# Sandwich block on eight cores: a rebuilt tail, centred output weights, and two hidden blocks left in f32

### What is the reference?

```python
def _layernorm(x, axis=-1, eps=1e-05):
    m = jnp.mean(x, axis=axis, keepdims=True)
    v = jnp.var(x, axis=axis, keepdims=True)
    return (x - m) / jnp.sqrt(v + eps)

# attention: 16 heads of 64, model width 128, causal
q = einsum('bsd,hed->bhse', x, wq)   # k and v alike
scores = einsum('bhse,bhte->bhst', q, k) / 8     # masked above the diagonal
heads = einsum('bhst,bhte->bhse', softmax(scores), v)
attn = concat(heads) @ wo.T
# ffn: hidden 384, int32 weights times 1/127
h = silu(x @ wg.T) * (x @ wu.T)
ffn = h @ wd.T

x = x + _layernorm(attn(_layernorm(x)))      # x: (4, 1024, 128) f32
x = x + _layernorm(ffn(_layernorm(x)))
```

### What was edited?

- The output weights are centred: VectorE sums each weight row over the output channels in one reduction over 128x1024 f32, GpSimd takes the mean off while it scales. y then has mean zero, so the mean of x + norm(y) is that of x. The reduction stands in VectorE's order ahead of slot 4 of head 3, and the first group of output weights moves in GpSimd's order from slot 3 of head 3 to slot 3 of head 4. Its scaling is one instruction per pair instead of one per group of two.
- In the tail the two halves are woven: statistics of both halves of y first, the sum's variance from fewer dependent steps, the sum made from x itself, all four norms of the sum on VectorE but the last, which is GpSimd's. ScalarE's pass that made x1 is gone.
- PE transposes both halves first, then runs all six gate/up blocks in a row; within a block both high products stand ahead of both low ones.
- The last two of six blocks of h are multiplied as f32 with f32 down weights: no high part, no low part. ScalarE makes the f32 weights with one more cast.

```diff
-OUTPUT_WEIGHTS = {("st", 3, 3): 0, ("st", 6, 2): 1, ("st", 9, 2): 2, ("st", 12, 2): 3}
+OUTPUT_WEIGHTS = {("st", 4, 3): 0, ("st", 6, 2): 1, ("st", 9, 2): 2, ("st", 12, 2): 3}
-H_LOW_DVE = 4
-H_LOW_POOL = [n for n in range(2 * HB) if n != H_LOW_DVE]
+X1_POOL = [3]
+H_WHOLE = [4, 5]
+H_LOW_DVE = []
+H_LOW_POOL = [n for n in range(2 * HB) if n not in H_LOW_DVE + H_WHOLE]
+OUTPUT_SUMS = ("st", 3, 4)
@@ TensorE
             def gate_up(m, hb):
 
                 n = m * HB + hb
-                if hb == 0:
-                    pe.wait_ge(x1T_lo_done, m + 1)
+                pe.wait_ge(x1T_hi_done, m + 1)
                 if n >= 4:
                     pe.wait_ge(h_done, n - 3)
-                for w in range(2):
-                    o, wf = ffn_bank(n)[:, w * TOK:(w + 1) * TOK], fT[:, w, hb * P:(hb + 1) * P]
-                    mm(o, wf, x1T_hi[:, m, :], start=True, stop=False)
-                    last = mm(o, wf, x1T_lo[:, m, :], start=False, stop=True)
+                parts = [(ffn_bank(n)[:, w * TOK:(w + 1) * TOK], fT[:, w, hb * P:(hb + 1) * P]) for w in range(2)]
+                for w, (o, wf) in enumerate(parts):
+                    mm(o, wf, x1T_hi[:, m, :], start=(w == 0), stop=False, skip_group_check=True)
+                pe.wait_ge(x1T_lo_done, m + 1)
+                for o, wf in parts:
+                    last = mm(o, wf, x1T_lo[:, m, :], start=False, stop=True, skip_group_check=True)
                 last.then_inc(gate_up_ready, 1)
@@ down(m)
+                    if n in H_WHOLE:
+                        pe.wait_ge(h_done, n + 1)
+                        pe.wait_ge(f_whole_made, 1)
+                        for c in range(2):
+                            last = mm(z_tok(m)[c], h_f[:, m, hb, c * P:(c + 1) * P], f_whole[:, hb * P:(hb + 1) * P],
+                                      start=(hb == 0), stop=(hb == HB - 1))
+                        continue
@@ order on TensorE
-            for m in range(2):
-                keep_warm(KEEP_WARM[2 * m])
-                x1_transposes(m)
-                keep_warm(KEEP_WARM[2 * m + 1])
-                for hb in range(HB):
-                    gate_up(m, hb)
+            keep_warm(17)
+            x1_transposes(0)
+            x1_transposes(1)
+            keep_warm(2)
+            gate_up(0, 0)
+            gate_up(0, 1)
+            gate_up(0, 2)
+            gate_up(1, 0)
+            gate_up(1, 1)
+            gate_up(1, 2)
             down(0)
             down(1)
@@ ScalarE
+                if f == 2:
+                    nc.scalar.copy(f_whole[:, :], f_int[:, 2, :]).then_inc(f_whole_made, 1)
...
-            x1_norm(0)
             x1T_high(0)
+            x1T_high(1)
             silu(0, 0)
-            x1_norm(1)
             silu(0, 1)
+            h_high(0, 0)
             silu(0, 2)
-            x1T_high(1)
-            for hb in range(HB):
-                h_high(0, hb)
-            for hb in range(HB):
-                silu(1, hb)
-            for hb in range(HB):
-                h_high(1, hb)
-            for i in range(BLOCKS):
-                x1_whole(i)
+            h_high(0, 1)
+            silu(1, 0)
+            h_high(0, 2)
+            silu(1, 1)
+            h_high(1, 0)
+            silu(1, 2)
             z_minus(0)
             z_minus(1)
@@ VectorE
+            def output_sums():
+
+                dve.wait_ge(w_in[3], 16)
+                nc.vector.tensor_reduce(w_sum[:, :], w_raw[:, 3, :, :], AX_X, ALU.add).then_inc(w_out_summed, 1)
+                dve.wait_ge(w_out_summed, 1)
+                ts(w_mean[:, :], w_sum[:, :], W_SCALE / DIM, None, ALU.mult).then_inc(w_out_mean, 1)
...
+                if item == OUTPUT_SUMS:
+                    output_sums()
...
-            stats(2, y_tok(0))
+            y_stats(0)
+            y_stats(1)
+            y_stats(2)
+            y_moments(0)
+            y_stats(3)
+            padded(2, 2, ATT_EPS)
+            y_moments(1)
             covariance(0)
-            variance(2, 2, ATT_EPS)
+            padded(3, 2, ATT_EPS)
             covariance(1)
-            stats(3, y_tok(1))
+            y_weights()
             covariance(2)
-            moments(3, 2)
-            partial_variance(0)
-            padded(3, 2, ATT_EPS)
+            y_variances()
+            covariance(3)
+            both_variances()
             sum_variance(0)
-            covariance(3)
-            sums(0)
+            whole_sum(0)
+            whole_sum(1)
+            sum_variance(1)
+            whole_sum(2)
             x1_norm(0)
-            partial_variance(1)
-            sum_variance(1)
-            x1T_low(0)
-            sums(1)
             x1_norm(1)
-            for hb in range(HB):
-                gated(0, hb)
+            whole_sum(3)
+            x1_norm(2)
+            x1T_low(0)
             x1T_low(1)
-            for hb in range(HB):
-                gated(1, hb)
-            h_low(H_LOW_DVE)
-            for m in range(2):
-                dve.wait_ge(z_ready, m + 1)
-                stats(6 + m, z_tok(m))
-                variance(6 + m, 2, EPS * FFN_DIV * FFN_DIV)
-            dve.wait_ge(x1_done, BLOCKS)
-            for m in range(2):
-                result(m)
+            gated(0, 0)
+            gated(0, 1)
+            gated(0, 2)
+            gated(1, 0)
+            gated(1, 1)
+            gated(1, 2)
+            z_norm(0)
+            z_norm(1)
+            result(0)
+            result(1)
@@ GpSimd
             def output_weights(g):
 
                 pool.wait_ge(w_in[3], 16)
                 raw, hi, lo = (t[:, 3, 2 * g:2 * g + 2, :].rearrange("p u c -> p (u c)") for t in (w_raw, w_hi, w_lo))
-                gp.tensor_scalar(raw, raw, W_SCALE, 0.0, ALU.mult, ALU.add).then_inc(w_out_scaled, 1)
-                pool.wait_ge(w_out_scaled, g + 1)
+                pool.wait_ge(w_out_mean, 1)
+                for u in range(2 * g, 2 * g + 2):
+                    gp.tensor_scalar(w_raw[:, 3, u, :], w_raw[:, 3, u, :], W_SCALE, w_mean[:, u:u + 1], ALU.mult,
+                                     ALU.subtract).then_inc(w_out_scaled, 1)
+                pool.wait_ge(w_out_scaled, 2 * g + 2)
                 gp.tensor_copy(hi, raw).then_inc(w_out_hi, 1)
                 pool.wait_ge(w_out_hi, g + 1)
                 gp.tensor_tensor(lo, raw, hi, ALU.subtract).then_inc(w_out_lo, 1)
...
             make_rstd(2, 2)
+            make_rstd(3, 2)
             make_rstd(4, 2)
-            make_rstd(3, 2)
             make_rstd(5, 2)
-            pool.wait_ge(shift_done, 2)
-            gp.tensor_tensor(left[:, :], own_mv[:, :, 0], shift[:, :], ALU.subtract).then_inc(mean_left, 1)
-            for n in H_LOW_POOL:
...
+            x1_norm(3)
+            h_low(0)
+            h_low(1)
+            h_low(2)
+            h_low(3)
+            make_rstd(6, 2)
+            make_rstd(7, 2)
```

More of the change, by code:

```diff
@@ L261, in build @@
         fT = sb("fT", [P, 3, HID], F16)
+        f_whole = sb("f_whole", [P, HID], F32)
         xn = sb("xn", [P, TILES, DIM], F32)
@@ L298, in build @@
         yn = sb("yn", [P, BLOCKS, DIM], F32)
-        x1 = sb("x1", [P, BLOCKS, DIM], F32)
         x1n = sb("x1n", [P, BLOCKS, DIM], F32)
@@ L304, in build @@
         own_mv = sb("own_mv", [P, BLOCKS, 2], F32)
-        own_var, twice_cov, half_var, shift, bias = (
-            sb(n, [P, BLOCKS], F32) for n in ("own_var", "twice_cov", "half_var", "shift", "bias"))
-        left = sb("left", [P, BLOCKS], F32)
+        own_var, twice_cov, y_weight, y_var, both_var, cross = (
+            sb(n, [P, BLOCKS], F32) for n in ("own_var", "twice_cov", "y_weight", "y_var", "both_var", "cross"))
+        w_sum, w_mean = (sb(n, [P, PAIRS], F32) for n in ("w_sum", "w_mean"))
         x1T_hi = sb("x1T_hi", [P, 2, TOK], F16)
@@ L367, in build @@
             sem(n) for n in ("zeros_made", "maxima_cleared", "pads_made", "copies_made", "staged", "staged_lo"))
-        w_first_hi, w_first_lo, w_scaled, w_out_scaled, w_hi_done, w_lo_done, w_out_hi, w_out_lo, f_cast, xv_made = (
-            sem(n) for n in ("w_first_hi", "w_first_lo", "w_scaled", "w_out_scaled", "w_hi_done", "w_lo_done", "w_out_hi", "w_out_lo",
+        w_first_hi, w_first_lo, w_scaled, w_out_summed, w_out_mean, w_out_scaled, w_hi_done, w_lo_done, w_out_hi, w_out_lo, f_cast, xv_made = (
+            sem(n) for n in ("w_first_hi", "w_first_lo", "w_scaled", "w_out_summed", "w_out_mean", "w_out_scaled", "w_hi_done", "w_lo_done", "w_out_hi", "w_out_lo",
                              "f_cast", "xv_made"))
@@ L372, in build @@
             [sem(f"{n}{i}") for i in range(8)] for n in ("stats_done", "aggr_done", "veps_done", "rstd_done"))
-        act_normed, dve_normed = ([sem(f"{n}{i}") for i in range(2)] for n in ("act_normed", "dve_normed"))
+        dve_normed, pool_normed = (sem(n) for n in ("dve_normed", "pool_normed"))
         own_stats_done, own_moments_done, own_centred, own_var_made = (
             sem(n) for n in ("own_stats_done", "own_moments_done", "own_centred", "own_var_made"))
```

(148 more changed lines are left out.)

### What does the profiler show before the change?

The page is one execution under the profiler, slowest core; times in us unless marked ns, Lnnn a source line. Parts: engine busy times, 40 slices in busy tenths (PEclk is TensorE's granted clock), DMA queues, the critical chain, the costliest instruction groups (busy, mean ns, idle before and its releaser), DMA issues.

```text
span 153.7 us, 5340 instructions; the slowest of 8 cores (152.6 to 153.7 us)
## 1 busy us (share of the span) xinstructions
PE 141.7 (92%) x1971; PEld 105.0 (68%) x1971; DVE 130.9 (85%) x353; ACT 123.3 (80%) x267; POOL 120.7 (78%) x182
## 2 busy tenths in 40 slices
PE   6999898899899999999999999999999999997850
PEld 2343466487678886888789778778896897953630
DVE  2888999998979898989889888979899966888693
ACT  3148889888889988997999799979997999542881
POOL 0468999999859999999999999999898973015372
PEclk9999999999999999999999999999999999999998
DMA  4899467799548861971394059206910000000001
GB/s 133 180 199 220 116 157 167 153 225 239 155 132 189 190 159 23 213 157 61 67 219 98 4 114 216 52 0 143 208 37 0 4 4 0 4 0 0 6 0 68
DMA packets 12858, 16.57 MB, mean 108 GB/s; under 512 B 1760, under 2 KB 8416, under 8 KB 12832
## 3 DMA queue, kind: packets, MB, share of 16 engines
q1 hardware_dynamic: 12688, 16.16, 45.7%
q10 hardware_dynamic: 144, 0.07, 0.1%
HBM read 5.60 MB, written 0.26 MB: 38 GB/s over the span
## 4 chain that ended last, share of the span: by engine, by line
PE 45%; POOL 21%; DVE 12%; ACT 8%; DMA 6%; issue 6%; POOLq 1%; SPq 0%; DVEq 0%; ACTq 0%
POOL p_lo L1331 15%; PE st_ps L741 6%; PE st_ps L743 4%; PE s_ps L713 4%; PE o_ps L773 4%; DMA qs_all<-q_hi 4%; PE o_ps L777 4%; PE o_ps L774 3%; PE s_ps L715 3%; DMA x_sb<-xk 2%; ACT p_hi L947 2%; PE misc_ps L597 2%; DVE bst L1021 2%; PE misc_ps L613 2%; PE misc_ps L610 2%
## 5 line engine op out<-in xcount | busy, mean ns | idle before, releaser
L1331 POOL TENSOR_TENSOR p_lo<-p_f,p_hi 128x448 f16<-128x448 f32 (+1 forms) x73 | 76.2, 1068 | 5.0 <-ACT p_hi L947 4.7
L1103 DVE TENSOR_REDUCE part_max<-s_ps 128x1 f32<-128x512 f32 (+1 forms) x80 | 53.9, 684 | 0.9
L944 ACT ACTIVATE p_f<-st_ps 128x448 f32<-128x448 f32 (+1 forms) x80 | 46.4, 580 | 8.7 <-PE st_ps L744 8.2
L947 ACT ACTIVATE p_hi<-st_ps 128x448 f16<-128x448 f32 (+1 forms) x80 | 46.6, 583 | 0.0
L741 PE MATMUL st_ps<-qs_all,ks_all 128*128 128x512 f16 (+7 forms) x128 | 32.9, 285 | 0.6 <-ACT p_hi L947 0.3
L773 PE MATMUL o_ps<-v_ext,p_hi 128*128 128x65 f16 x300 | 32.9, 192 | 0.2 <-POOL p_lo L1331 0.2
L774 PE MATMUL o_ps<-v_ext,p_hi 128*128 128x64 f16 x300 | 33.0, 193 | 0.0
L777 PE MATMUL o_ps<-v_ext,p_lo 128*128 128x65 f16 x300 | 29.9, 194 | 0.0
L773 PEld LDWEIGHTS o_ps<-v_ext,p_hi 128*128 128x128 f16 x300 | 27.8, 98 | 2.2 <-POOL p_lo L1331 0.4
L743 PE MATMUL st_ps<-qs_all,ks_all 65*128 65x448 f16 (+6 forms) x112 | 29.1, 274 | 0.0
L774 PEld LDWEIGHTS o_ps<-v_ext,p_hi 128*128 128x128 f16 x300 | 26.1, 97 | 2.3
(11 more groups left out here) (221 smaller groups left out, 331.5 us busy)
## 6 DMA issues: line engine op xcount, KB each, us to landing
ks_all<-k_hi SPq DMA_DIRECT2D x14, 256.0 KB, 3.1
qs_all<-q_hi SPq DMA_DIRECT2D x14, 192.0 KB, 3.3
ks_all<-k_lo SPq DMA_DIRECT2D x14, 128.0 KB, 3.0
qs_all<-aux_q SPq DMA_DIRECT2D x3, 384.0 KB, 5.8
qs_all<-q_hi SPq DMA_DIRECT2D x14, 64.0 KB, 3.1
qs_all<-q_lo SPq DMA_DIRECT2D x14, 64.0 KB, 2.8
ks_all<-aux_k SPq DMA_DIRECT2D x3, 256.0 KB, 7.2
x_sb<-xk SPq DMA_DIRECT2D x2, 256.0 KB, 3.8
```

Of the source, the lines that this page charges most:

```text
L944: nc.scalar.activation(p_f[:, j, 0:SLOT_WIDTH[j]], scored, ACT.Exp)
L947: nc.scalar.activation(slot_part(p_hi, h, j), scored, ACT.Exp).then_inc(exp_done, 1)
L1103: nc.vector.tensor_reduce(part_max[:, h % 2, cols], s_ps[:, n % 2, 0:len(parts) * keys].rearrange("p (i k) -> p i k", k=keys), AX_X, ALU.m ...
L1331: gp.tensor_tensor(slot_part(p_lo, h, j), p_f[:, j, 0:SLOT_WIDTH[j]], slot_part(p_hi, h, j), ALU.subtract).then_inc(lo_done["pool"], 1)
```

### How fast was the old version?

| | |
|---|---|
| median of three runs | 155.7 us (155.67 to 156.02) |
| profiled execution | 155.5 us, span 153.7 us on the slowest core (core 4) |
| spans of the eight cores | 152.6 to 153.7 us |
| busy, share of the span | PE 92%, VectorE (DVE) 85%, ScalarE (ACT) 80%, GpSimd (POOL) 78% |
| between 50 and 60 us, busy | PE 10.00, POOL 9.62, ACT 8.85, DVE 8.51 us |
| between 136 and 142 us, busy | PE 5.06, DVE 5.50, POOL 2.76, ACT 1.32 us |
| between 142 and 149 us, busy | PE 5.84, ACT 6.07, DVE 5.25, POOL 3.61 us |

### What happened to the run time?

The changed kernel took 160.28 us (median of five runs, 159.80 to 161.13) against 155.76 us, 4.5 us slower by the medians, where 0.8 us faster was forecast. The ratios leave out some executions, of the kernel before too, in which a core or a die shows a lower clock and which are 2 to 10% longer. All eight cores are slower, by 3.2 to 5.0 us of span. The profiled execution took 159.8 us.

What follows compares the result with a forecast made beforehand. The sum rested on the tail, where everything lies on one chain, and head 4, where PE first needs output weights: 155.7 - 1.5 (tail) + 0.7 (body) = 154.9 us, range 153.8 to 155.9.

Steps and rivals of the forecast that it cites:

- The tail gains 1.5 us: Tail: weaving both halves of the tokens brings the last result to about 149.4 us against 150.95, 1.5 us off the end.
- forecast start of the gate/up products: Tail: with both halves woven, the first gate/up product comes at about 142.1 us.
- the second half's: Tail: the second half's gate/up products start at about 143.4 us, 1.4 us earlier, with six blocks in a row.
- z's first statistics: Tail: VectorE starts the first z norm near 146.6 us and the second near 147.5.
- the f32 products: Tail, after the last h near 146.6 us: two f32 products replace the cast and the 0.69 us subtraction on the chain.
- the last low part of h before: Tail of the kernel before: the second half's last low part of h was taken to end at 148.09 us.
- The extra scaling instructions and the reduction over 1,024 elements hit engines with some slack: Body: the added scaling and reduction meet engines with some slack; the whole body was charged 0.7 us.
- The later place of the first group costs 0.6 to 2 us: Head 4: output weights ready between 57.4 and 58.9 us, so PE waits 0.6 to 2 us, part of it made up.
- The strongest adverse case: Body: PE's full 2 us wait plus delayed row maxima lose over 2 us, giving 156.3 us; slower by over 0.3%: 0.15.

### Why was the prediction wrong?

The kernel came out at 160.28 us, 4.6 us slower by the ratio of 1.0297, where 154.9 us, 0.8 us faster, was forecast. **The main cause is GpSimd's scaling of the output weights by (multiply, subtract): 0.72 us for 128x128, where (multiply, add) on the same tile takes 0.37.** With the mean negated and add in the place of subtract, and nothing else touched, the ratio fell from 1.0297 to 1.0068 (1.0031 to 1.0105), which is 3.6 us.

- **The tail gains 1.5 us: right in its mechanism, too large.** From y's first statistics to the last result the kernel took 15.16 us before and 14.18 after, on every core to 0.02 us. The forecast start of the gate/up products (6.3 us behind y, 6.4 measured), of the second half's (7.6, measured 7.7) and of z's first statistics (10.8, measured 10.7) held. The mis-sized term is the f32 products: two were reckoned to follow the last h at once. In TensorE's order they stand behind the last f16 low part, so four of them, 1.11 us, ran after 152.06 us, and the second statistics of z came 12.25 us behind y, not 11.7. The forecast also took the wrong row for the last low part of h before: 148.09 us is the end of VectorE's, but GpSimd's came later, as the row below of the kernel before shows (it ends at 148.62); the sum does not use it. With the old body and the new tail the kernel took 154.84 us, 0.7 us faster than before. The 0.3 us between that and 1.0 is, as far as the steps between heads show, the f32 cast of the down weights on ScalarE (0.51 us long, 0.4 us in the step), which the sum did not charge.

```profile
147.14 1.48 POOL L1401 TENSOR_TENSOR h_lo<-h_f,h_hi 128x256 f16<-128x256 f32 x2 [0.51 <-ACT h_hi L995]
```

- **"The extra scaling instructions and the reduction over 1,024 elements hit engines with some slack": this step failed.** The prediction gave the new scaling no price of its own. Each of the four groups took 2.6 us, not 1.6. And GpSimd had no slack where it counted. It was busy for 9.4 to 9.7 us in each 10 us from 50 to 110 us of the kernel before, and at head 10 it already ran 5.5 us behind ScalarE, and TensorE already waited 0.5 us for it. The step before head 11 follows this lag: the lag grew by 1.7 us with the change and by 1.3 us with the mean read as a constant, and the step by 1.7 us (on cores that kept their clock) and by 1.4 us. Where the lag was as before, so was the step (8.4 us).
- **A wait can cost twice.** In the profiled execution the 2.1 us wait was followed by 1.2 GHz for about 3 us on four of eight cores, and that made the step 3.3 us longer instead of 1.7. With a wait of 1.7 to 1.8 us no core lost its clock. The slowest core of that execution is one of the four (157.9 us; the longest that kept its clock took 157.3). The forecast had no such term.
- **The delay also changed an order of start.** Just ahead of the last head's first exponential a low part on GpSimd and one on VectorE start within 0.11 us of each other. In the changed kernel GpSimd's was first, and VectorE's took 1.41 us in place of 0.62, which cost 0.6 us on every core. With add for subtract VectorE's was first again and the 0.6 us were gone.
- **The reduction: wrong too, by 1.5 us.** With add for subtract, the first group in its old place and the sums one slot earlier, the kernel took 156.27 us, against 154.84 with neither sums nor centring. VectorE's idle time (it was busy for 8.8 us of 10 between 40 and 50 us of the kernel before) was no room in front of the copy that starts head 4: TensorE waited 1.24 us for it. The second instruction per group, 0.3 us, lies in the same difference; the steps behind head 5 do not show it.
- **The later place of the first group costs 0.6 to 2 us: wrong.** It was the only cost given a price, 0.7 us in the sum. Alone it made 154.99 us of 154.84, no difference. With a group that takes 2.6 us it costs 1.5 us before head 5, and then the sums' delay hides it: without the sums TensorE waited 1.31 us for that group, and the kernel gained only 0.3%, within the noise.

From one kernel to the next the differences are 0.7 us gained by the tail with its cast, 1.5 lost by the sums with centring by add, 0.3 (within the noise) by the later places of the first group and the sums, and 3.6 by subtract, which make the 4.6 us but for rounding. They follow one order of edits; in another order the shares of the sums and the place would differ, as these two hide each other. The strongest adverse case, 156.3 us, had a wait for the first group and late row maxima, both before head 5. It had neither the price of the scaling nor the wait in head 10, and was 4 us short.

### What carries over to other kernels?

Price an instruction on GpSimd from a row with the same operations, not only the same shape, and there try (multiply, add) of a negated operand in place of (multiply, subtract). When an engine is 95% busy, its reserve is not the 5% that is idle but how far it may fall behind before another engine waits. Compare the end of its work with the end of what feeds it, slot by slot, and see whether there is a wait at the largest lag already. When two delays end in the same stretch, taking one away shows nothing, so take both out and put one back at a time.

### What did the runs show that was not expected?

- GpSimd, `tensor_scalar` on 128x128 f32: (multiply, add) with constants 0.30 us, with the addend in a tile 0.37; (multiply, subtract) with a constant 0.65, with a tile 0.72. The norm by (subtract, multiply) with both operands in tiles took it 0.82 us, and VectorE 0.33. The Trainium skill, "GPSIMD Engine Reference", section "3.1 Elementwise — side-by-side cycle accounting", describes elementwise work there as a loop in software whose price per element depends on what the loop's body does. These rows fit that, as the price follows the operations at one shape; none shows the loop itself.
- TensorE's clock fell to the half level after a wait of 2.1 to 2.2 us on four of eight cores, and in the run without sums on five; on none after 1.7 to 1.8 us. One core of the run with add for subtract shows the half level too, behind an idle TensorE of 1.94 us early in the span.
- Two low parts of 128x448, one on GpSimd and one on VectorE, that start within 0.11 us of each other: the one that starts first keeps its time (1.04 us on GpSimd, 0.61 on VectorE), and the other takes longer (1.41 us on VectorE, 1.47 on GpSimd).
- VectorE's scaling of 128x8 values took 0.90 us in the changed kernel and 0.17 us one slot earlier. In the changed kernel it started at 49.59 us on core 6, 0.16 us behind a low part of GpSimd's, and ended with it (50.49 and 50.46 us); one slot earlier GpSimd was idle beside it. That is the pattern of the point above, but no run tested it; the time lost before head 5 was much the same (15.7 and 15.8 us).
